# Attention with four PSUM banks for scores and one for transposed probabilities, in place of three and two

### What does this kernel compute?

```python
def attention(x, Wq, Wk, Wv, Wo):            # B = 8, S = 256, 16 heads, 4 groups
    xr = rope(x)
    Q, K, V = ...                             # (xr @ Wq), (xr @ Wk), (xr @ Wv), split by heads
    scores = jnp.einsum('bghsd,bgtd->bghst', Q, K) / jnp.sqrt(jnp.float32(D_K))
    mask = jnp.triu(jnp.full((S, S), -1000000000.0), k=1)
    attn = jax.nn.softmax(scores + mask, axis=-1)
    out = jnp.einsum('bghst,bgtd->bghsd', attn, V)
    return out.transpose(0, 2, 1, 3).reshape(B, S, D_MODEL) @ Wo
```

### What does the change do?

The score banks become a ring of four (bank 5 joins them), and the transposed probabilities have bank 4 alone. The scores of head g wait for the exponentials of head g-4 where they waited for those of head g-3, and the turn of head g waits for the copy of head g-1 where it waited for that of head g-2. The order of work on each engine is not changed.

```diff
-        SC = [bank[2], bank[3], bank[7]]
+        SC = [bank[2], bank[3], bank[7], bank[5]]
         XB, HB, YB = bank[0], bank[1:4], bank[4:6]
-        PTp = bank[4:6]
+        PTp = bank[4]
...
             def scores(g):
...
-                if g >= 3:
-                    pe.wait_ge(s_exp, g - 2)
-                f = flat(SC[g % 3])
+                if g >= 4:
+                    pe.wait_ge(s_exp, g - 3)
+                f = flat(SC[g % 4])
...
             def turn(g):
                 pe.wait_ge(s_exp, g + 1)
-                if g >= 2:
-                    pe.wait_ge(s_pte[g % 2], g // 2)
-                f = flat(PTp[g % 2])
+                if g:
+                    pe.wait_ge(s_pte[(g - 1) % 2], (g - 1) // 2 + 1)
+                f = flat(PTp)
```

More of the change, by code:

```diff
@@ L740, in evac @@
                     act.wait_ge(s_pv, (g - 2 * HPG) // HPG + 1)
-                act.activation(PTs[:, g % (2 * HPG), :], flat(PTp[g % 2])[:, 0:3 * P], ACT.Copy).then_inc(s_pte[g % 2], 1)
+                act.activation(PTs[:, g % (2 * HPG), :], flat(PTp)[:, 0:3 * P], ACT.Copy).then_inc(s_pte[g % 2], 1)
             act.wait_ge(s_vz, 1)
@@ L1303, in evac @@
                     dve.wait_ge(s_pv, (g - 2 * HPG) // HPG + 1)
-                dve.tensor_copy(PTs[:, g % (2 * HPG), :], flat(PTp[g % 2])[:, 0:3 * P]).then_inc(s_pte[g % 2], 1)
+                dve.tensor_copy(PTs[:, g % (2 * HPG), :], flat(PTp)[:, 0:3 * P]).then_inc(s_pte[g % 2], 1)
             norms(0)
```

### What did one profiled run look like?

How to read it: one execution, slowest core, us unless ns; L and a number is a source line. 1 busy time by engine, 2 the same in 40 slices (tenths; PEclk the granted TensorE clock), 3 DMA queues, 4 the chain that set the end, 5 groups by cost and what they waited for, 6 DMA issues and landing times.

```text
span 994.1 us, 16116 instructions
## 1 busy us (share of the span) xinstructions
PE 657.2 (66%) x5084; PEld 591.5 (60%) x5084; DVE 534.8 (54%) x1859; ACT 343.1 (35%) x1116; POOL 338.5 (34%) x376
## 2 busy tenths in 40 slices
PE   1710000043787878877876299797898797999995
PEld 1510000021576666666664299797898797999994
DVE  4328886784668777777675244243343243444442
ACT  1310000001566666665774033232332232333331
POOL 3000000002552232232122383875867776232132
PEclk9965555565689998999999599898998899999997
DMA  8062111003430000000001375776665782112121
GB/s 239 21 106 32 35 23 17 13 0 127 134 121 13 33 23 11 33 23 12 34 28 38 111 231 136 214 221 175 183 173 143 217 233 43 21 32 32 22 35 18
DMA packets 83436, 83.41 MB, mean 84 GB/s; under 512 B 42825, under 2 KB 71473, under 8 KB 83249
## 3 DMA queue, kind: packets, MB, share of 16 engines
q0 software_dynamic: 26592, 59.84, 22.6%
q1 hardware_dynamic: 52288, 21.29, 9.0%
q10 hardware_dynamic: 4496, 1.57, 0.6%
HBM read 64.51 MB, written 18.12 MB: 83 GB/s over the span
## 4 chain that ended last, share of the span: by engine, by line
PE 32%; DVE 27%; POOL 13%; DMA 10%; issue 9%; ACT 6%; SPq 2%; POOLq 1%; ACTq 0%; DVEq 0%
PE bank L1006 10%; POOL wsplit L551 8%; PE bank L1021 6%; DMA wsplit<-in_W 5%; DVE align L1083 4%; PE bank L945 3%; PE bank L961 2%; DVE attention L1304 2%; DVE align L1081 2%; DVE mn L1080 2%; PE bank L866 2%; PE bank L900 2%; DVE nm L1298 1%; DMA out<-X,ids 1%; ACT attention L734 1%
## 5 line engine op out<-in xcount | busy, mean ns | idle before, releaser
L1006 PE MATMUL bank<-KZ,wsplit 128*128 128x256 f32 x1920 | 255.8, 287 | 13.2 <-POOL wsplit L551 11.7
L1006 PEld LDWEIGHTS bank<-KZ,wsplit 128*128 128x128 f32 x1920 | 244.0, 194 | 14.0 <-issue 14.0
L1360 DVE SCALAR_TENSOR_TENSOR bank<-bank,b2T,X 128x256 f32<-128x256 f32 x160 | 78.8, 493 | 216.0 <-ACT X L778 216.0
L778 ACT ACTIVATE X<-bank,b1T 128x256 f32<-128x256 f32 x160 | 75.8, 474 | 254.5 <-PE bank L1006 254.5
L1021 PE MATMUL bank<-wsplit,QT 128*128 128x256 f32 x960 | 144.9, 292 | 7.0 <-DVE QT L1351 4.7
L1021 PEld LDWEIGHTS bank<-wsplit,QT 128*128 128x128 f32 x960 | 127.9, 195 | 14.7 <-DVE QT L1351 8.0
L551 POOL TENSOR_TENSOR wsplit<-raw,wsplit 128x1024 fp32r<-128x1024 f32 x48 | 113.5, 2388 | 35.6 <-DMA wsplit<-in_W 34.5
L945 PE MATMUL bank<-ident,attention 128*128 128x128 f32 x384 | 70.0, 294 | 49.3 <-DVE attention L1304 29.1
L819 PE MATMUL bank<-CE,rowin 8*120 8x15 f32 x2 | 0.6, 365 | 147.5 <-DVE align L1117 147.5
L536 POOL DMA_DIRECT2D raw<-in_W x24 | 19.1, 795 | 222.9 <-DVE X L1142 216.3
L819 PEld LDWEIGHTS bank<-CE,rowin 8*120 8x120 f32 x2 | 0.5, 295 | 147.9 <-DVE align L1117 147.9
(11 more groups left out here) (223 smaller groups left out, 1156.4 us busy)
## 6 DMA issues: line engine op xcount, KB each, us to landing
raw<-in_W POOLq DMA_DIRECT2D x24, 1024.0 KB, 5.6
wsplit<-in_W POOLq DMA_DIRECT2D x24, 1024.0 KB, 9.2
X<-expert_rows SPq DMA_DIRECT2D x21, 256.0 KB, 2.7
expert_rows<-padrow SPq DMA_DIRECT2D x8, 260.0 KB, 3.3
X<-in_x SPq DMA_DIRECT2D x8, 256.0 KB, 5.1
dist_skewed<-align SPq DMA_DIRECT2D x4, 512.0 KB
align<-dist_skewed SPq DMA_DIRECT2D x4, 512.0 KB, 6.8
out<-X SPq DMA_DIRECT2D x8, 256.0 KB, 2.1
```

What stands on the lines that cost most here:

```text
L778: act.activation(silu[:, f % 2, :], HB[f % 3][:, 0, :], ACT.Silu, bias=b1T[:, e, f:f + 1]).then_inc(s_silu, 1)
L1006: last = pe.matmul(HB[f % 3][:, j, :], w[:, c, o], x[:, c, :], start=(c == 0 and k == 0), stop=(c == 1 and k == 2))
L1360: dve.scalar_tensor_tensor(HB[f % 3][:, 0, :], HB[f % 3][:, 1, :], b2T[:, e, f:f + 1], silu[:, f % 2, :], ALU.add, ALU.mult).then_inc(s_hb, 1)
```

### How fast was the old version?

| | |
|---|---|
| time, median of 3 runs | 988.88 us (986.73 to 992.73) |
| the profiled execution | 995.84 us, its span 994.1 us |
| span of the heads' score matmuls (L934), first to last start | 255.7 to 528.1 us |
| 256 to 536 us, busy | PE 224.03, DVE 202.43, ACT 184.28 of 280 us |
| granted TensorE clock in windows of 35 us from 256 us | 0.74, 1.00, 0.95, 0.92, 0.99, 0.95, 0.95, 1.00 |
| TensorE: product with V (L961), one group | 0.86 us |
| TensorE: jobs between heads | projection L866 1.56 us, output product L900 1.99 us, rank L916 to L920 1.8 us, four transposes (L874, L880, L895) 0.54 to 0.63 us |
| ScalarE: jobs between heads | L672 0.63, L710 0.59, L719 0.60, L694 0.59, L681 to L686 together 1.1 us |
| VectorE: jobs between heads | L1202 0.68, L1217 0.68, L1223 1.39, L1180 0.72, L1186 0.88, L1241 0.69 us |

### What was expected?

TensorE was taken to set the pace, about 35 us per sequence. Six full sequences losing 10 to 13 us each, first and last perhaps 5, made 70 to 88, likeliest +82: 1071 us, range 1035 to 1105 (8 in 10).

### Faster or slower?

Slower: a run takes 14.2% more time than it did.

The changed kernel takes 1132.54 us (median of 4 runs, 1129.59 to 1132.83) where the kernel before took 989.39 us in the same comparison: 14.2% slower, ratio 1.1422, 95% interval 1.1391 to 1.1452. The loss is 143 us. The forecast was 1071 us, with a range of 1035 to 1105.

A forecast was written before the change was run, and what follows sets the result against it.

The forecast's parts named there:

- The fourth score bank removes nothing: TensorE's list: scores stand behind the turns and no row shows them waiting for exponentials, so a fourth bank gains nothing.
- The wait for the copy becomes one head tighter: TensorE's turns: each needs the copy of the turn before it; the turn at 409.76 moves by over 2 us.
- A loop over two heads: Scores to exponentials 1.55 us, exponentials 0.82, copy 0.49, with handovers and turn about 3.3 us; eight make 26.4 per sequence.
- A sequence takes 45 to 48 us in place of 35: Heads' stage: loops plus the engines' jobs per sequence; six full sequences lose 10 to 13 us each.
- the sum: Per sequence: loops 26.4 us, TensorE's jobs 11, ScalarE's about 5, VectorE's 2 to 5, in all 45 to 48.
- First mis-sized term: TensorE's jobs after odd turns, no longer hidden: V products 3.4, projection 1.6, output 2.0, rank 1.8, transposes 2.2, in all 11 us.
- Second mis-sized term: First and last sequences, which lack half the jobs: they lose perhaps 5 us.
- Third term: Per sequence, ScalarE's jobs between exponentials and copy add about 5 us, VectorE's ahead of its copies 2 to 5.
- TensorE sets the pace before the change: Where the change acts, TensorE is busy 224 of 280 us, about 35 us per sequence, and sets the pace.
- The other side: Copies ready early, loop below TensorE's pace, fourth bank absorbs uneven jobs: near 985 us; within 1% 0.04, faster 0.02.

### Why was the prediction wrong: the side right, the size short by 62 us?

The main cause of the measured outcome: with one PSUM bank for transposed probabilities, TensorE can't transpose a head until VectorE or ScalarE has copied the head before, and in their lists that copy stands behind the maxima or exponentials and the jobs of the step before. The three engines then go in turn in place of side by side, and TensorE, which stands idle in between, is granted a lower clock: 0.72 in place of 0.94 over the heads' stage, which grew from 276.9 to 413.2 us. With this bank taken away alone, and the scores left in their three banks, the kernel took 1133.1 us, against 1132.5 for the whole change and 989.4 before it.

- **The fourth score bank removes nothing, since the scores stand behind the turns in TensorE's list.** Right. With three score banks and the single bank the time was within 1 us of that with four, with no difference that the runs can tell apart.
- **The wait for the copy becomes one head tighter: a turn (TensorE's transpose of one head) waits for the copy of the head just before.** Right. The turns' waits for VectorE's and ScalarE's copies rose from 29.1 and 20.1 us to 65.7 and 49.1, and from 50 turns to 99 of the 128.
- **A loop over two heads takes about 3.3 us without jobs.** Right in size. Steps with no jobs between them show it: turns at 460.36 and 463.83 us in the trace after, 3.47 us for two heads, at a granted clock of 0.50. The same steps one sequence earlier took 3.12 us at 0.92.

```profile
460.36 0.87 PE L945 MATMUL bank<-ident,attention 128*128 128x128 f32 x3 [1.31 <-DVE attention L1304]
...
462.21 0.88 PE L945 MATMUL bank<-ident,attention 128*128 128x128 f32 x3 [0.24 <-ACT attention L741]
...
463.83 0.87 PE L945 MATMUL bank<-ident,attention 128*128 128x128 f32 x3
```

- **A sequence takes 45 to 48 us in place of 35, and the first and last lose perhaps 5.** This sum is the step that failed. (Its terms, 26.4 us of loops, 11 of TensorE's jobs, 5 of ScalarE's and 2 to 5 of VectorE's, make 44.4 to 47.4.) From the first turn of a sequence to the first of the next, the six full sequences took 35.9 us on average before and 53.4 after: 17.5 more each, where the sum had 10 to 13. The first and last (this one up to its last turn) took 16.9 and 14.3 us more. Three terms were mis-sized. These are the third sequence before and after, and the fourth after:

```profile
327.79:364.57 36.78, 29.16 (x246) 23.86 (x247) 27.11 (x90) 23.88 (x94) 9.67 (x12) 0.95 0.07 23
```

```profile
358.12:408.97 50.85, 34.94 (x246) 29.06 (x247) 27.03 (x91) 24.66 (x92) 9.64 (x12) 0.80 0.05 16
408.97:463.83 54.86, 40.57 (x247) 33.02 (x247) 26.74 (x89) 24.75 (x92) 9.59 (x12) 0.69 0.04 15
```

- **First mis-sized term: every duration was taken at the clock of before.** The sum priced TensorE's jobs by rows of a stretch with a granted clock of 0.99 (near the upper of the engine's two levels, 2.4 GHz) and did not ask what the new gaps would do to it. In the heads' stage the clock fell from 0.94 to 0.72; by an estimate from this mean, TensorE spent over half of the stage at the lower level, 1.2 GHz. It was busy 297.4 us with the matmuls that had taken it 221.4. One stretch of the changed kernel, from a turn over a product with V and the output product to the next turn, shows the price, as the same work met both levels in one trace. In the second sequence, at a clock of 1.00, and in the fourth, at 0.68:

```profile
321.58 0.86 PE L961 MATMUL bank<-attention 128*32 128x256 f32 x16
322.37 2.00 PE L900 MATMUL bank<-wo,attention 128*128 128x256 f32 x8
...
325.70 0.52 PE L945 MATMUL bank<-ident,attention 128*128 128x128 f32 x3 [0.94 <-DVE attention L1304]
```

```profile
425.51 1.51 PE L961 MATMUL bank<-attention 128*32 128x256 f32 x16
426.95 2.96 PE L900 MATMUL bank<-wo,attention 128*128 128x256 f32 x8
...
431.25 0.52 PE L945 MATMUL bank<-ident,attention 128*128 128x128 f32 x3 [0.94 <-DVE attention L1304]
```

  The wait at the end is 0.94 us in both, and from turn to turn it is 4.57 us in the one (321.13 to 325.70) and 6.53 in the other (424.72 to 431.25). The slower matmuls lie in the loop here and are paid in full. Over the whole kernel, filling the gaps with 512 unused matmuls raised the clock of the stage to 0.86 and took 33.8 us off, to 1098.7 us; the same 512 in the kernel before made it no faster (ratio 0.9977 to 1.0038). So about 34 of the 143 us hang on the clock at the least, if the added matmuls themselves do nothing but cost time, as the kernel before suggests. With eight unused matmuls per gap, in one run, the time was 1108.0 us. But two of its sequences ran at a clock of 1.00 throughout and took 48.2 us each, added work and all, where the changed kernel's had taken 50.9 and 54.9. At the clock for which the sum was made, a sequence therefore needs at most 48.2 us, close to the 45 to 48 that it gave.
- The Trainium skill, page "TensorE: Matmul & The Clock Gate", section "What's actually happening", has this as a rule: "the default state is throttled, and activity releases the throttle." The two traces agree: the same matmuls with 55.5 us of idle time in the stage ran at 0.94, with 115.8 us at 0.72.
- **Second mis-sized term: the first and last sequences, which lack half the jobs, lose perhaps 5 us each.** They lost 16.9 and 14.3 us, 21 us more than the 10 together. A sequence with few jobs still has its eight loops, 26.4 us by the prediction's own figure, and the last one had taken only 27.1 us before. The size for the first is loose: it was 43.4 us in place of 51.1 (9.2 in place of 16.9 more than before) in the run with the single bank alone, and a VectorE cast ahead of one copy took 4.46 us in the one trace and 0.29 in the other, for a reason that was not looked into.
- **Third term: VectorE's and ScalarE's jobs ahead of the copies add 2 to 5 and about 5 us per sequence.** That these jobs count was right. With every copy moved ahead of the jobs the kernel took 1078.7 us, 53.9 less, and the wait for VectorE's copies went from 65.7 to 4.1 us. A full sequence went from 53.4 to 46.8 us, a gain of 6.6 where the term had 7 to 10. But this is net of a new wait for ScalarE's copies (49.1 to 81.2 us, as VectorE's jobs then stood ahead of the maxima) and includes a clock that rose from 0.72 to 0.81, so the term's own size was not measured apart. One job can be priced: the norms of a later sequence stand ahead of one copy in six of the eight sequences. There two turns lay 5.90 us apart (439.96 and 445.86), and in the seventh sequence, with the same work but no norms and the same clock of 0.50, 4.33 us. So the norms alone cost 1.6 us per sequence, much of the 2 to 5 that the sum gave to all of VectorE's jobs.
- **TensorE sets the pace before the change.** Too strong as put, though little hung on it. With 512 more matmuls in the kernel before, TensorE was busy for 262.7 us of the stage in place of 221.4, and the kernel was no slower. What set the pace beside TensorE's work was not taken apart.
- **The other side: the loop of 3.3 us per two heads stays below TensorE's 2.19 us per head, and the fourth bank absorbs uneven jobs.** The bare loop did stay below it (3.12 to 3.47 us for two heads). The time still didn't stay, for two reasons that the runs show: the jobs stood in the loop (moving the copies ahead of them gave 53.9 us), and the fourth score bank absorbed nothing (1132.5 us with it, 1133.1 without).

What stays open: how exactly the 143 us divide between waits and clock. The runs give bounds alone, as no kernel here had the waits of the change at the clock of before without added work. For the fourth sequence they are these: of the 17.6 us that it lost (37.2 to 54.9), at least 6.7 hang on the clock (48.2 us at 1.00, with eight unused matmuls per head).

### What carries over to other kernels?

A ring of buffers is judged at the place where its wait stands in the lists, not by its number: count for each wait what the engine that frees the buffer still has ahead of the freeing instruction, in its own order. Taking a bank from a ring of two turned a handover with a step of slack into one with none, and a fourth bank for a wait that never bound bought nothing. A stretch with few jobs is not spared: the loop remains when the jobs are gone. When a change opens gaps in TensorE's work, price its matmuls between the gaps at the lower clock too, and widen the range by it; where a copy must be tight, put it ahead of jobs that nobody waits for, and see what these jobs then stand ahead of.

### What did the runs show of the hardware that was not expected?

The granted clock fell although the gaps were short. With the single bank alone TensorE waited 99 times for a copy, 108.7 us in all, 1.1 us on average and never over 2.1 us, and the clock of the stage was 0.70 where it had been 0.94 before. The busy share doesn't put the kernels in order: TensorE was busy for 80% of the stage in the kernel before, at 0.94, and for 82% with four unused matmuls per gap, at 0.86. The clock of the same work also differs within one trace: a product with V and an output product of the changed kernel with the scores behind them ran at 1.00 in two sequences and at 0.68 in five, 4.57 us from turn to turn against 6.5. And 512 added matmuls of 128 columns cost nothing measurable in the kernel before, where the turn's waits for the copies fell from 49.2 to 8.3 us and the clock rose from 0.94 to 0.99.
